# A selective scan's sums over states in two halves of 256 steps, with the projections' chunks begun in a later tile

## What was changed

A group's sum is no longer made in one piece in every fourth tile (w modulo 4 is 1) but in two halves of 256 steps, the first in tile w modulo 4 = 1 and the second two tiles later (w modulo 4 = 3). The count `summed` goes up only after the second half. The chunks of the projections begin in tile 5 instead of tile 1, and the turns of the next rows and the second set of projections begin four tiles later (40 and 48 instead of 36 and 44).

```diff
-    NORM_AT, TURN_AT, TURN_STEP, OUT_AT = 14, 36, 2, 44
+    NORM_AT, TURN_AT, TURN_STEP, OUT_AT = 14, 40, 2, 48
+
+    FIRST_CHUNK = 5
...
-    tile, soft_free = 1, 0
+    tile, soft_free = FIRST_CHUNK, 0
...
-                def sum_group(g):
+                def sum_half(g, part):
+
                     it, q = divmod(g, TILES // GROUP)
-                    if q == 0 and it:
-                        pe.wait_ge(y_out, it)
-                    pe.wait_ge(multiplied, GROUP * (g + 1))
+                    if part == 0:
+                        if q == 0 and it:
+                            pe.wait_ge(y_out, it)
+                        pe.wait_ge(multiplied, GROUP * (g + 1))
+                    steps = slice(TT // 2 * part, TT // 2 * (part + 1))
                     for r in range(GROUP):
-                        last = nc.tensor.matmul(y_ps[STATE * r:STATE * (r + 1), :], gather[:, q], hc[:, (GROUP * g + r) % 8],
-                                                start=q == 0, stop=q == TILES // GROUP - 1)
-                    last.then_inc(summed, 1)
+                        last = nc.tensor.matmul(y_ps[STATE * r:STATE * (r + 1), steps], gather[:, q], hc[:, (GROUP * g + r) % 8, steps],
+                                                start=q == 0 and part == 0, stop=q == TILES // GROUP - 1 and part == 1)
+                    if part:
+                        last.then_inc(summed, 1)
...
-                    if w >= 2 * GROUP and w % GROUP == 1:
-                        sum_group(w // GROUP - 2)
+                    if w >= 2 * GROUP and w % 2:
+                        sum_half(w // GROUP - 2, w % GROUP // 2)
...
                 for g in (2, 1):
-                    sum_group(UP * HALF_TILES // GROUP - g)
+                    for part in range(2):
+                        sum_half(UP * HALF_TILES // GROUP - g, part)
```

## The program it belongs to

```python
def _selective_scan(x, dt, A, B, C):      # 512 channels, 32 states, 1024 steps
    def step(h, inp):
        x_t, dt_t, B_t, C_t = inp
        dA = jnp.exp(dt_t[..., None] * A)
        h = dA * h + (dt_t * x_t)[..., None] * B_t[:, :, None, :]
        y = jnp.einsum('bgpn,bgn->bgp', h, C_t)
        return (h, y)
...
zxbcdt = u @ in_proj_w.T                  # z, x, B, C, dt_raw
dt = jax.nn.softplus(dt_raw @ dt_proj_w.T + dt_proj_b)
y = _selective_scan(x, dt, A, Bm, Cm)
y = y + x * D_param
y = y * jax.nn.silu(z)
return y @ out_proj_w.T
```

## The kernel as it stood

| what | value |
|---|---|
| time, median of 3 runs (lowest, highest) | 952.26 us (944.42, 957.01) |
| span of the profiled execution, slowest core | 937.5 us |
| spans of the 8 cores | 914.2 to 937.5 us |
| busy over the span: PE, DVE, ACT, POOL | 818.4, 710.6, 478.7, 598.2 us |
| scans of the first half (128 tiles) | start 39.0 to 296.5 us, mean 1211 ns |
| scans of the second half (128 tiles) | start 298.2 to 547.2 us, mean 1269 ns |
| product with B on DVE, on POOL | mean 669 ns (x224), 1284 ns (x32) |
| product with C on POOL | mean 1306 ns (x256) |
| window 39 to 50 us: PE and DVE busy, PE clock | 10.93 and 5.83 of 11 us, 0.50 |
| window 165 to 300 us: PE, DVE, POOL busy, clock | 121.00, 127.94, 124.12 of 135 us, 0.74 |
| window 300 to 345 us: PE, DVE, POOL busy, clock | 30.95, 41.38, 36.85 of 45 us, 0.50 |
| window 345 to 547 us: PE, DVE, POOL busy, clock | 174.92, 190.42, 182.40 of 202 us, 0.85 |
| DVE idle in 39 to 50 us, put down to PE's spreads | 3.9 and 2.2 us |
| POOL's product with B, waiting for the sums in `y_ps` | 12.9 us in 14 waits |

### Profiler output for the unedited kernel

The page is one execution under the profiler, slowest core; times in us unless marked ns, Lnnn a source line. Parts: engine busy times, 40 slices in busy tenths (PEclk is TensorE's granted clock), DMA queues, the critical chain, the costliest instruction groups (busy, mean ns, idle before and its releaser), DMA issues. The chain is left out here.

```text
span 937.5 us, 10518 instructions; the slowest of 8 cores (914.2 to 937.5 us)
## 1 busy us (share of the span) xinstructions
PE 818.4 (87%) x3436; PEld 463.0 (49%) x3436; DVE 710.6 (76%) x923; ACT 478.7 (51%) x775; POOL 598.2 (64%) x461
## 2 busy tenths in 40 slices
PE   3898879899988758888898969999899898899898
PEld 3543334343322213333444438888778786555455
DVE  6789889998999989998999963474674552744665
ACT  5667666576564455565777735243343121344353
POOL 3177879998998868887999945133333480255163
PEclk9799769799755558857999988888888999988799
DMA  7324462082163730701712029523332459354001
GB/s 227 88 65 112 108 164 76 31 202 90 65 127 91 194 106 3 166 4 48 143 45 80 0 60 277 169 68 124 112 113 68 126 159 266 78 100 127 2 2 45
DMA packets 69158, 96.79 MB, mean 103 GB/s; under 512 B 7024, under 2 KB 29808, under 8 KB 69104
## 3 DMA queue, kind: packets, MB, share of 16 engines
q1 hardware_dynamic: 69104, 96.13, 38.3%
HBM read 67.46 MB, written 24.90 MB: 99 GB/s over the span
## 5 line engine op out<-in xcount | busy, mean ns | idle before, releaser
L494 POOL TENSOR_TENSOR s_hc<-s_h,s_C_in 128x512 f32<-128x512 f32 x256 | 328.3, 1306 | 76.2 <-DVE s_h L864 70.5
L700 ACT ACTIVATE s_dt_ps<-s_dt_ps,s_negA 128x512 f32<-128x512 f32 x256 | 167.5, 660 | 119.2 <-PE s_dt_ps L1057 113.7
L1057 PE MATMUL s_dt_ps<-s_both_in,s_spread 64*128 64x512 f32 x252 | 152.4, 605 | 25.5 <-DVE s_h L864 25.4
L1076 PE MATMUL s_dtx_ps<-s_both_in,s_spread 64*128 64x512 f32 x252 | 136.9, 577 | 37.8 <-DVE s_dtxB L847 37.0
L864 DVE TENSOR_TENSOR_SCAN s_h<-s_dt_ps,s_carry,s_dtxB 128x512 f32<-128x512 f32 x128 | 160.9, 1269 | 7.3 <-issue 7.3
L847 DVE TENSOR_TENSOR s_dtxB<-s_dtx_ps,s_B_in 128x512 f32<-128x512 f32 x224 | 149.9, 669 | 21.3 <-PE s_dtx_ps L1076 14.0
L864 DVE TENSOR_TENSOR_SCAN s_h<-s_dt_ps,s_dtxB 128x512 f32<-128x512 f32 x128 | 155.0, 1211 | 7.6 <-DVE s_dtxB L847 4.0
L1076 PEld LDWEIGHTS s_dtx_ps<-s_both_in,s_spread 64*128 64x128 f32 x252 | 52.1, 224 | 128.9 <-DVE s_dtxB L847 85.6
L1464 POOL TENSOR_TENSOR s_w_tail<-s_raw,s_w_head 128x1536 fp32r<-128x1536 f32 x14 | 50.1, 3576 | 99.6 <-ACT s_w_head L1360 99.6
L1057 PEld LDWEIGHTS s_dt_ps<-s_both_in,s_spread 64*128 64x128 f32 x252 | 55.5, 220 | 85.0 <-DVE s_h L864 75.4
L1084 PE MATMUL s_y_ps<-s_hc,s_gather 128*32 128x512 f32 x512 | 90.3, 786 | 2.9 <-POOL s_hc L494 2.9
(11 more groups left out here) (367 smaller groups left out, 1576.5 us busy)
## 6 DMA issues: line engine op xcount, KB each, us to landing
both_s<-s_parts SPq DMA_DIRECT2D x28, 256.0 KB, 3.0
s_both_in<-both_s SPq DMA_DIRECT2D x28, 256.0 KB, 6.6
s_C_in<-C_s SPq DMA_DIRECT2D x28, 256.0 KB, 8.2
s_k_stack<-k_s SPq DMA_DIRECT2D x12, 512.0 KB, 7.9
k_s<-s_kq_out SPq DMA_DIRECT2D x8, 512.0 KB, 4.0
s_raw<-gate_w SPq DMA_DIRECT2D x14, 256.0 KB, 3.8
s_raw<-up_w SPq DMA_DIRECT2D x14, 256.0 KB, 4.6
s_raw<-down_w SPq DMA_DIRECT2D x14, 256.0 KB, 4.9
```

Source lines behind the costliest of these rows:

```text
L494: nc.gpsimd.tensor_tensor(hc[:, w % 8], h[:, w % 8], C_in[:, it % 2, v % 4], ALU.mult).then_inc(multiplied, 1)
L700: nc.scalar.activation(decay(w), decay(w), ACT.Exp, scale=negA[:, i:i + 1]).then_inc(exp_done, 1)
L1057: nc.tensor.matmul(decay(w), spread[0:64, q], both_in[0:64, u, r, :], start=True, stop=True).then_inc(dt_ready, 1)
L1076: nc.tensor.matmul(dtx_ps[:, n % 2], spread[64:P, q], both_in[64:P, u, r, :], start=True, stop=True).then_inc(dtx_ready, 1)
```

## On the chip

Run time went up by 6.2%.

The changed kernel takes 1005.63 us (1000.94 to 1015.76, four runs) against 950.89 us (944.42 to 957.01, four runs) before; the ratio is 1.062, with an interval of 1.0564 to 1.0676. An execution in which one die shows a lower granted clock than the other takes longer whatever the kernel, so the ratios here leave such executions out while the medians hold all of them: that is why 1.062 is not 1005.63 / 950.89, and why the kernel with only the softplus steps moved has a single time to go by, 994.58 us against a median of 944.72 us before. The profiled execution has a span of 1000.9 us.

The account below looks back on a forecast made before the run. VectorE was taken to set the pace from 39 to 547 us; 34 us of losses, less a quarter to a third, 9 us of gains and a few for the clock, were said to leave about +20 us: 972 us, range 954 to 988.

Parts of the forecast that it names:

- VectorE sets the pace: From 39 to 547 us VectorE is the limit: busy 190.42 of 202 us between 345 and 547 us; TensorE comes next.
- The product with B on GpSimd in the second half: Scans wait for this GpSimd product: +1.5 us at half clock, +0.6 us at full clock, about +24 us in all.
- The forecast chain: Second half, full clock: 0.1 + 0.5 + 0.6 + 1.4 = 2.6 us against VectorE's own 1.94 us of scan and product.
- The evacuation waits: VectorE's evacuation starts about 1.3 us later, 2 us at half clock; seven fall inside the tiles: about +10 us.
- A quarter to a third comes off: Taken off the 34 us of losses, as TensorE and ScalarE get ahead in stalls and VectorE's side work fills some.
- The first half gains: Half-sums save VectorE perhaps 5 us of waits for spreads, emptier tiles 1 to 4 another 4 us.
- the emptier first tiles: Tiles 1 to 4: save 4 us of the 6.1 us that VectorE idles before 50 us.
- the smoother sums: Halves spread a sum's TensorE time over two tiles, saving VectorE perhaps 5 us of waits for spreads.
- two readers: Consumers close behind the later sum: VectorE's evacuation, about +10 us, and GpSimd's product with B, about +24 us.
- 34 us: Losses before any deduction: about +10 us for the evacuations and about +24 us for GpSimd's product with B.
- 9 us of gains: VectorE idles less: perhaps 5 us of waits for spreads and 4 us before 50 us.
- a few for the clock: Deduction of a few us where the clock rises.

## Looking back

### Why the prediction was right in its direction and wrong in its size

**The cause.** The loss is the two tiles by which the finished sum comes later. With the same split into halves, but both halves in the old tile, the kernel took 935.27 us against 938.36 us before (ratio 0.9964); with the second half two tiles later the ratio is 1.062. The sum itself is not urgent. What costs most is work of GpSimd that does not need it but stands behind the wait for it in program order. With the product with B and the softplus steps moved ahead of that wait, and the evacuation one tile later, the sums just as late, the kernel took 954.69 us against 945.29 us (ratio 1.0136, interval 1.0009 to 1.0263), so about 13 us of the loss remain.

The prediction said 972 us, with 988 us as its upper end; measured were 1005.63 us. It named the late sum and forecast slower, but it took the first half of the scans for a gain, and this half alone lost 18.8 us. Point by point:

1. *VectorE sets the pace, and a new wait on it counts.* Right. The scans and products take as long as before (1215 and 1274 ns for a scan, 1211 and 1269 before; 673 ns for a product with B, 669 before), and the halves grew by 62 us; VectorE's idle time grew from 21.6 to 40.7 us in the window of the first half and from 15.2 to 59.0 us in that of the second.

2. *The product with B on GpSimd in the second half comes 1.5 us late at half clock and 0.6 us late at full clock, about 24 us in all.* The mechanism and the size at half clock were right: a wait of 1.51 us stands in the trace there, link by link as forecast (spread, half-sum, product, scan). The size at full clock was not. Sorted by the granted clock in the 5 us ahead of each, 14 of the 27 waits fell at 0.50, 1.59 us each, and nine at 0.97 or more, 1.25 us each, twice the forecast; the other four lay between. The forecast chain held only the spread, the half-sum and the product. In four of the nine, of 1.75 to 2.10 us, the half-sum had ended and GpSimd was still in side work that stands ahead of the product; at 597.57 us of the trace after, for one, the half-sum is done, and the product starts at 599.01 us. All 27 sum to 39.2 us, not 24. Moving this product ahead of the wait took the second half from 292.2 to 263.9 us and the ratio from 1.062 to 1.0362, about 24 us; that this is the forecast's own total is partly luck, because the waits were longer than forecast and not all of their length came back. The clock played a smaller part: over the second half it fell from 0.79 to 0.69, and between 320 and 380 us, where TensorE is busy 38.91 of 60 us, it was 0.50, the lower of its two levels. With the sums as late but the work behind the wait freed, the second half ran at 0.79 again, so the lower clock came with the stalls. The Trainium skill, page "TensorE: Matmul & The Clock Gate", section "What's actually happening", calls the throttled rate the default state that activity releases; the trace agrees, with 0.50 in the stretch of 60 us of that half in which TensorE was busy least and 0.56 to 0.89 in the other four.

3. *The evacuation waits 1.3 us at full clock and 2 us at half clock, about 10 us.* The waits were sized right (1.19 and 1.92 us in the trace, 11.9 us in seven). Their price is not shown: with the evacuation one tile later the waits were gone and the ratio was 1.0615 against 1.062, with room for about 7 us, while the two halves were 8 us shorter in the trace.

4. *A quarter to a third comes off because TensorE and ScalarE get ahead in the stalls.* About right in size where it can be read. With the product with B moved ahead, 33 us of VectorE's waits for it went (37.1 to 4.1 us, medians of the eight cores), the second half became 28 us shorter, and the time 24 us: a seventh to a quarter came off. The reason given was not tested; by the code TensorE's spread for a tile waits for the scan three tiles back, so it can't get far ahead while VectorE stands.

5. *The first half gains: 4 us from the emptier first tiles, some 5 us from the smoother sums, and no loss but a few evacuations.* This is the step that failed most. The 4 us came true (with only the chunks moved: 933.97 against 938.36 us). The smoother sums saved nothing: over both halves VectorE waited 19.2 us for the spreads of dt·x, 14.0 us before. And the first half grew from 259.4 to 278.2 us. GpSimd also makes steps of the softplus there, behind its wait for the sums; in one place it stood 3.40 us, ScalarE then 4.25 us for the softplus, and VectorE 4.03 us for a decay that ScalarE had not reached. With those steps moved ahead of the wait the first half took 264.0 us and the kernel 994.58 against 944.72 us (one time, no interval). The prediction listed only two readers behind the wait and missed this third one. It had asked who waits for the sum, not what else stands behind that wait.

6. *The terms leave about +20 us.* They do not. Of 34 us a quarter to a third off leaves 23 to 26, less 9 us of gains 14 to 17, less a few for the clock some 12 us, or about 964 us. The forecast stood nearer to the measured time than its own terms.

The Trainium skill, page "Trainium Architecture — The Big Picture", section "Inside one NeuronCore", says that every engine has its own instruction stream and that they synchronise only through semaphores. In this case that is how the delay travelled: 3.40 us in GpSimd's stream became 4.03 us in VectorE's, by way of ScalarE's, though no data of the sum was used by either.

**What stays open.** Splitting a sum over two tiles for a smoother TensorE was never tried with the sum finishing in its old tile (the first half two tiles earlier), so its gain is not known. With the product with B, the softplus steps and the evacuation all freed the second half is still 10 us longer than before (259.1 against 248.9 us). VectorE's waits for GpSimd's product make 4.7 us of that on the slowest core; the rest is not accounted for, and a cost of the late sum by itself is not excluded. What each kind of work costs in time is less sure than in the halves of the traces: the ratios of the three kernels with one kind freed come to some 33 us together, the kernel with all of them freed to some 46 us.

### What to carry to other kernels

Before a result is made later, list everything that stands behind the waits for it in each engine's program order, not only its readers; in this kernel two kinds of unrelated work behind one wait on GpSimd made most of a 6% loss (29.8 and 14.2 us of the 62 us by which the two halves grew). Where an engine must wait for something late, put work that feeds the limiting engine ahead of the wait: together with a later evacuation that took the ratio from 1.062 to 1.0136 here. And a long wait in a table is not a price: with 67.5 us of GpSimd's waits for the sums left in place, but nothing known to be urgent behind them, the kernel lost some 13 us, and removing VectorE's own 11.9 us of waits for the evacuation did not move the timed ratio.

### What was not expected of the hardware

A half-sum of 256 steps took 0.64 us at full clock and 1.08 us at half clock (at 85.28 and at 352.53 us of the trace after), where the whole sum of 512 steps took 1.06 and 1.93 us: two halves made apart cost about 0.2 us more than the whole. Made one right behind the other they cost nothing more; in the kernel with both halves in the old tile:

```profile
64.07 1.07 PE L1089 MATMUL s_y_ps<-s_hc,s_gather 128*32 128x256 f32 x16
```

Over the kernel the sums kept TensorE busy 90.3 us before and 108.6 us in the changed kernel, which ran at a lower clock too, but 93.0 us with both halves in the old tile.
